# Segment memory: where grown keys are copied and turned, and which engine takes the minimum

**Profiler page.** One profiled execution on the slowest core, in us unless ns is written; L12 is line 12 of the kernel. 1 busy time (PEld: TensorE's weight loads), 2 busy tenths in 40 slices (PEclk: granted clock), 3 DMA queues, 4 the chain that ended last, 5 costly groups with the idle time before them and its releaser, 6 DMA issues. The chain is left out here.

```text
span 2517.8 us, 42962 instructions
## 1 busy us (share of the span) xinstructions
PE 2043.0 (81%) x12301; PEld 1650.8 (66%) x12301; DVE 1518.1 (60%) x4088; ACT 1205.0 (48%) x3384; POOL 678.1 (27%) x943
## 2 busy tenths in 40 slices
PE   2689998696588789998599699999999557888976
PEld 1466666596477656666498477777777436777763
DVE  6688884413477678884421555555554446777873
ACT  1155553221277145554221466666664226766751
POOL 0133333132155123334132000000003104554531
PEclk6799999798699689999799799999999779999997
DMA  0000000695111000001497100000000011111101
GB/s 24 30 26 25 25 30 25 220 331 197 37 28 24 25 28 25 25 23 34 151 316 247 53 14 13 12 12 12 21 1 26 24 41 39 43 27 42 35 1 40
DMA packets 128250, 148.12 MB, mean 59 GB/s; under 512 B 15046, under 2 KB 91372, under 8 KB 128108
## 3 DMA queue, kind: packets, MB, share of 16 engines
q1 hardware_dynamic: 121516, 132.30, 17.0%
q0 software_dynamic: 4416, 12.06, 1.3%
q10 hardware_dynamic: 2176, 2.10, 0.2%
HBM read 108.93 MB, written 11.27 MB: 48 GB/s over the span
## 5 line engine op out<-in xcount | busy, mean ns | idle before, releaser
L1918 POOL TENSOR_TENSOR prob<-prob,share 128x256 f32<-128x256 f32 (+3 forms) x384 | 253.9, 667 | 282.1 <-DVE share L2053 277.6
L889 POOL TENSOR_TENSOR prob<-prob,share 128x128 f32<-128x128 f32 (+3 forms) x256 | 184.3, 720 | 356.0 <-DVE share L934 355.5
L1965 ACT ACTIVATE prob<-ps,shift 128x256 f32<-128x256 f32 (+3 forms) x384 | 191.6, 499 | 46.1 <-DVE shift L2046 39.0
L2061 DVE TENSOR_TENSOR pt_lo<-ps,pt_hi 128x256 fp32r<-128x256 f32 (+3 forms) x384 | 173.9, 453 | 65.6 <-ACT pt_hi L1976 56.1
L1976 ACT ACTIVATE pt_hi<-ps 128x256 fp32r<-128x256 f32 (+3 forms) x384 | 157.5, 410 | 97.1 <-PE ps L2140 96.6
L991 ACT ACTIVATE pt_hi<-ps 128x128 fp32r<-128x128 f32 (+3 forms) x256 | 112.4, 439 | 189.0 <-PE ps L1046 188.9
L2140 PE MATMUL ps<-ident,prob 128*128 128x128 f32 x864 | 163.8, 281 | 40.9 <-DVE pt_lo L2061 30.2
L2046 DVE TENSOR_REDUCE shift<-ps 128x1 f32<-128x256 f32 (+3 forms) x384 | 172.3, 449 | 31.4 <-PE ps L2130 31.0
L1035 PE MATMUL ps<-kt,qt 128*128 (+4 forms) x512 | 182.8, 440 | 0.0
L1584 PE MATMUL ps<-xt,up 128*128 128x128 f32 x1472 | 176.3, 280 | 0.0
L1584 PEld LDWEIGHTS ps<-xt,up 128*128 128x128 f32 x1472 | 172.8, 196 | 0.1
(11 more groups left out here) (446 smaller groups left out, 5737.8 us busy)
## 6 DMA issues: line engine op xcount, KB each, us to landing
up<-in_L_ffn_w SPq DMA_DIRECT2D x92, 512.0 KB, 6.8
dn<-in_L_ffn_w SPq DMA_DIRECT2D x46, 512.0 KB, 5.3
queries_in<-u SPq DMA_DIRECT2D x96, 128.0 KB, 2.3
keys_in<-u SPq DMA_DIRECT2D x80, 64.0 KB, 2.0
at<-in_L_ffn_wq SPq DMA_DIRECT2D x32, 128.0 KB, 2.2
vg_hi<-v_hi SPq DMA_DIRECT2D x16, 256.0 KB, 2.7
vg_lo<-v_lo SPq DMA_DIRECT2D x16, 256.0 KB, 2.9
given<-rows SPq DMA_DIRECT2D x4, 1024.0 KB
```

The source lines that it names most:

```text
L889: nc.gpsimd.tensor_tensor(prob[:, d, 0:keys(n)], prob[:, d, 0:keys(n)], share[:, d, :].to_broadcast([P, keys(n)]), ALU.mult).then_inc(p_no ...
L1918: nc.gpsimd.tensor_tensor(prob[:, d, 0:keys], prob[:, d, 0:keys], share[:, d, :].to_broadcast([P, keys]), ALU.mult).then_inc(p_normed, 1)
L1965: nc.scalar.activation(prob[:, n % PDEEP, 0:keys], ps[:, SB + n % SDEEP, 0:keys], ACT.Exp, bias=shift[:, n % SDEEP, :], accum_out=total[:, ...
L2061: V.tensor_tensor(pt_lo[here], ps[:, TB + n % 2, 0:keys].rearrange("p (k q) -> p k q", q=P), pt_hi[here].bitcast(F32), ALU.subtract).then_ ...
```

**Timings so far.**

- median of 3 runs: 2521.64 us
- the profiled execution's own time: 2519.51 us
- its span in the trace: 2517.8 us
- mean granted TensorE clock: 0.908
- busy share: PE, DVE, ACT, POOL: 81%, 60%, 48%, 27%
- one turn of the middle (1598.5 to 1659.5 us), 61.0 us: busy PE, DVE, ACT, POOL: 57.75, 31.02, 40.95, 4.52 us
- granted clock in that stretch: 0.97

**Task.**

```python
B, S, D = (2, 512, 256); H, DK, DV = (16, 128, 128); SEG = 64
def step(carry, seg):
    mem, z = carry
    qq, kk, vv = seg
    sigma_q = jax.nn.elu(qq) + 1.0
    scores = jnp.einsum('bhsk,bhtk->bhst', qq, kk) / scale
    scores = jnp.where(causal_mask, scores, -jnp.inf)
    att_dot = jax.nn.softmax(scores, axis=-1) @ vv
    att_mem = sigma_q @ mem / (sigma_q @ z)
    sigma_k = jax.nn.elu(kk) + 1.0
    delta = vv - sigma_k @ mem / (sigma_k @ z)
    mem_new = mem + jnp.einsum('bhsk,bhsv->bhkv', sigma_k, delta)
    z_new = z + sigma_k.sum(axis=-2, keepdims=True).transpose(0, 1, 3, 2)
    att = beta * att_mem + (1.0 - beta) * att_dot
    return (mem_new, z_new), att.reshape(Bsz, SEG, H * DV) @ Wo
```

**Modification.** GpSimd copies the grown keys of a chain (a multiplication by 1.0) into the prob buffer with their halves swapped, 2 copies of 128 x 256 per chain, and signals kept; TensorE then turns whole 128 x 128 blocks, 4 per chain instead of 8 half blocks. The growth function's minimum is taken by VectorE (below) out of PSUM, after ScalarE's plain copy of the same bank (qk_saved), and ScalarE takes the exponential of it. VectorE's order is below(n + 1), then sigma(n).

```diff
--- before.py
+++ after.py
@@ -2336,6 +2336,8 @@
             v = st.sb("v", [P, BATCH, TPB, HP, P])
             sk = st.sb("sk", [P, CH, TPB, P])
             prob = st.sb("prob", [P, 2, SEQ])
+            one = st.sb("one", [P, 1])
+            keys_kept = prob[:, :, :].rearrange("p n (j r s) -> p n j r s", j=TPB, r=2)
             pt = st.sb("pt", [P, 2, SEQ])
             shift = st.sb("shift", [P, 2, TPB])
             total = st.sb("total", [P, 2, TPB])
@@ -2346,8 +2348,9 @@
             recall = st.sb("recall", [P, CH, TPB, P])
             w_hi_ready, w_ready = st.sem("w_hi_ready"), st.sem("w_ready")
             proj_done, neg_ready, grown_ready = st.sem("proj_done"), st.sem("neg_ready"), st.sem("grown_ready")
+            qk_saved = st.sem("qk_saved")
             proj_used, v_done, v_saved = st.sem("proj_used"), st.sem("v_done"), st.sem("v_saved")
-            sk_turned, sk_saved = st.sem("sk_turned"), st.sem("sk_saved")
+            sk_turned, sk_saved, kept, one_set = st.sem("sk_turned"), st.sem("sk_saved"), st.sem("kept"), st.sem("one_set")
             recalled = [st.sem(f"recalled{g}") for g in range(HP)]
             delta_ready = [st.sem(f"delta_ready{g}") for g in range(HP)]
             updated = [st.sem(f"updated{g}") for g in range(HP)]
@@ -2384,7 +2387,24 @@
 
             @block.gpsimd
             def _(pool):
+                nc.gpsimd.memset(one[:, :], 1.0).then_inc(one_set, 1)
+                pool.wait_ge(one_set, 1)
+
+                def keep(turn, first, z):
+
+                    pool.wait_ge(proj_used, NPROJ * turn + 2 * z + 2)
+                    if z >= 2:
+                        pool.wait_ge(sk_turned, CH * turn + z - 1)
+                    elif not first:
+                        pool.wait_ge(pt_done, CH * turn)
+                    for r in range(2):
+                        last = nc.gpsimd.tensor_tensor(keys_kept[:, z % 2, :, r, :], sig[:, z, :, 2 - r, :],
+                                                       one[:, :].unsqueeze(2).to_broadcast([P, TPB, SEG]), ALU.mult)
+                    last.then_inc(kept, 1)
+
                 def emit(turn, first, last):
+                    for z in range(CH):
+                        keep(turn, first, z)
                     for z in range(CH):
                         pool.wait_ge(share_ready, CH * turn + z + 1)
                         view = prob[:, z % 2, :].rearrange("p (j k) -> p j k", j=TPB)
@@ -2406,13 +2426,12 @@
 
                     for n in range(NPROJ):
                         act.wait_ge(proj_done, NPROJ * turn + n + 1)
+                        A(qk[:, n // 2, n % 2, :], ps[:, AT[n % NB], :], ACT.Identity,
+                          scale=SCALE if n % 2 else 1.0).then_inc(qk_saved, 1)
+                        act.wait_ge(neg_ready, NPROJ * turn + n + 1)
                         if not (first and n < 2):
                             act.wait_ge(proj_used, NPROJ * turn + n - 1)
-                        A(neg[:, n % 2, :], ps[:, AT[n % NB], :], ACT.Relu, scale=-1.0).then_inc(neg_ready, 1)
-
-                        A(qk[:, n // 2, n % 2, :], ps[:, AT[n % NB], :], ACT.Identity, scale=SCALE if n % 2 else 1.0)
-                        act.wait_ge(neg_ready, NPROJ * turn + n + 1)
-                        A(grown[:, n % 2, :], neg[:, n % 2, :], ACT.Exp, scale=-1.0).then_inc(grown_ready, 1)
+                        A(grown[:, n % 2, :], neg[:, n % 2, :], ACT.Exp).then_inc(grown_ready, 1)
                     for n in range(BATCH * TPB):
                         b, j = n // TPB, n % TPB
                         act.wait_ge(v_done, BATCH * TPB * turn + n + 1)
@@ -2422,6 +2441,7 @@
                           ACT.Identity).then_inc(v_saved, 1)
 
                     def exponent(z):
+                        act.wait_ge(sk_turned, CH * (turn + 1))
                         act.wait_ge(shift_ready, CH * turn + z + 1)
                         if not (first and z < 2):
                             act.wait_ge(pt_done, CH * turn + z - 1)
@@ -2505,7 +2525,17 @@
                         V.tensor_scalar(sk[:, z, :, :], ps[:, DB if z % 2 else TB, :].rearrange("p (j d) -> p j d", j=TPB),
                                         -1.0, None, ALU.mult).then_inc(sk_saved, 1)
 
+                    def below(n):
+                        dve.wait_ge(proj_done, NPROJ * turn + n + 1)
+                        if not (first and n < 2):
+                            dve.wait_ge(grown_ready, NPROJ * turn + n - 1)
+                        dve.wait_ge(qk_saved, NPROJ * turn + n + 1)
+                        V.tensor_scalar(neg[:, n % 2, :], ps[:, AT[n % NB], :], 0.0, None, ALU.min).then_inc(neg_ready, 1)
+
+                    below(0)
                     for n in range(NPROJ):
+                        if n + 1 < NPROJ:
+                            below(n + 1)
                         sigma(n)
                         if n % 2 and n > 2:
                             save_keys(n // 2 - 1)
@@ -2589,20 +2619,14 @@
                         last.then_inc(proj_done, 1)
 
                     def turn_keys(z):
-                        pe.wait_ge(proj_used, NPROJ * turn + 2 * z + 2)
+                        pe.wait_ge(kept, CH * turn + z + 1)
                         if z >= 2:
                             pe.wait_ge(sk_saved, CH * turn + z - 1)
                         elif not first:
                             pe.wait_ge(scaled, CH * turn)
                         for j in range(TPB):
-                            for r in range(2):
-                                out = ps[r * SEG:(r + 1) * SEG, DB if z % 2 else TB, j * P:(j + 1) * P]
-                                if r or j == 0:
-
-                                    last = T.matmul(out, sig[:, z, j, 2 - r, :], core.ident[:, :], start=True, stop=True,
-                                                    skip_group_check=True)
-                                else:
-                                    last = T.transpose(out, sig[:, z, j, 2 - r, :], core.ident[:, :])
+                            last = T.transpose(ps[:, DB if z % 2 else TB, j * P:(j + 1) * P],
+                                               keys_kept[:, z % 2, j, :, :].rearrange("p r s -> p (r s)"), core.ident[:, :])
                         last.then_inc(sk_turned, 1)
 
                     for n in range(NPROJ):
```

**Predicted.** The prediction took a chain of waits through all engines to replace TensorE as the pace of the projections; 2.2 + 1.2 - 1.9 = +1.5 us a turn, times 8, gave +12 us. It forecast 2533 us, range 2519 to 2544.

**After the run.** The edit cost 0.89% of the run time.

| | before | after |
|---|---|---|
| median | 2522.14 us (4 runs, 2521.53 to 2525.68) | 2545.31 us (4 runs, 2542.25 to 2548.2) |
| ratio of the times | | 1.0089, 95% interval 1.0071 to 1.0106 |
| the profiled execution's own time, its span | 2519.51, 2517.8 us | 2548.2, 2546.4 us |
| mean granted TensorE clock | 0.908 | 0.905 |

The change makes the kernel about 22 us slower (0.0089 of 2520 us). The profiled execution is the longest of the four, so its trace shows some us more than the median.

The account below looks back on a forecast made before the run.

Parts of the forecast that it names:

- the ring: Projections of a turn: chain through all engines between turns of keys, 5.7 us a lap, 0.6 longer than before, twice a turn.
- The start of a turn: Projections 0 to 2: VectorE's passes and the copies follow one another, about 7.1 us, so projection 4 starts 2.2 us later.
- The gain among the value projections: Value projections: chain 3's turn of keys, with whole transposes, gives back 1.7 to 1.9 us a turn.
- The chain's +12 us: Whole kernel: 2.2 + 1.2 - 1.9 = +1.5 us a turn, times 8 turns.
- The segment steps stay as they are: Segment steps of a turn: claimed unchanged, with no term in the sum.
- The way to the other side: Projections: handovers overlap and copies end before TensorE comes; pairs at about 3.9 us, 1.2 less each, kernel near 2505 us.

**Why the prediction was right in its direction and wrong in its size.**

**The main cause.** The changed kernel takes 2545.31 us in place of 2522.14 because its waits close a ring, and because TensorE's clock falls inside that ring. VectorE takes the minimum of the next projection ahead of the growth of this one. So the growth of a chain's keys waits for a projection that TensorE computes only after it has turned the keys of the chain before, and the ring closes. Its longer lap costs some 9 us, and the clock some 14 us (worked out below). With the order on VectorE alone turned round, the kernel took 2509.69 us beside 2518.4 us before; with the minimum given back to ScalarE and the rest of the change kept, 2486.77 us; with the minimum alone and nothing of the rest, 2568.73 us beside 2519.27 us. The first two are faster than the kernel before, the last 2.1% slower. With all of the change kept and only TensorE's turns of chains 0 to 2 put one projection later, which opens the ring at its other end, it took 2505.54 us.

**The ring: right, 0.2 us too long.** The prediction named this ring and gave one lap of it, two projections, 5.7 us against 5.09 before. At full clock, with TensorE kept busy by matmuls that nothing reads, it measured 5.50 us, so the two laps of a turn cost 0.8 us and not 1.2. Its parts held as well: minimum 0.69 us (0.68 forecast), two GpSimd copies 1.18 us (1.22).

**The start of a turn: right.** Projection 4, the first one behind a turn of keys, was to start 2.2 us later. Reckoned from VectorE's second memset of store, which opens a turn, it starts 1620.87 - 1613.48 = 7.39 us into the turn, against 1606.40 - 1601.23 = 5.17 us before: 2.2 us.

**The gain among the value projections: right, at the low end.** The turn of chain 3's keys was to give back 1.7 to 1.9 us, and the sum used 1.9; at full clock the part of a turn behind the projections measured 44.97 - 43.24 = 1.73 us less. These three terms together, forecast as +1.5 us a turn, came to (18.45 - 15.35) - 1.73 = +1.4 us when TensorE's clock was kept up.

**The clock: the step that failed.** The sum had no term for TensorE's clock, and took every duration from a stretch of before at full clock. It forecast a TensorE that waits in the projections and didn't ask what the waiting does to it. In the changed kernel TensorE idles 4.00 us in one piece, then, about 1 us later, the granted clock is 0.50 (1.2 in place of 2.4 GHz) for 3.4 us, and what runs then is the projection that the ring waits for: that lap took 6.28 us in place of 5.50. In four of the seven later turns the grant falls again in the next lap: GpSimd's copies of chains 0, 1 and 2 start at 1486.90, 1493.88 and 1501.03 us in one such turn, 6.98 and 7.15 us apart. With useless matmuls that filled the idle stretches and put nothing on the path, the projection part of a turn fell from a mean of 20.73 to 18.4 us, and the kernel to 1.0034 of the time before (1.0019 to 1.005), from 1.0089 (1.0071 to 1.0106). So of the 22 us, about 0.0055 x 2520 = 14 us are the clock and about 9 us the ring. By the two intervals the 14 can be 8 to 20 us and the 9 can be 5 to 13; the two traces, with 2.3 us less in the projections of each of 8 turns, have 18 us there, but that of the changed kernel is of its slowest run. The forecast was +11 us and a range up to 2544 us; the measured median is 2545.31 us. The chain's +12 us lies within its interval; the term that was missing, the clock's, is about as large or larger.

The Trainium skill, "TensorE: Matmul & The Clock Gate", Part 1, says that the array drops to half rate after TensorE has been idle and comes back after sustained work. This case's trace agrees in the turn shown, with the 4.00 us of idling, the grant of 0.50 behind it, and 1.00 again after 3.4 us with TensorE busy throughout. Other stretches of idling, told in the last section, show that the length of one stretch alone doesn't decide it.

**"The segment steps stay as they are": not quite.** Their work is the same, but their clock isn't. Take the part of a turn behind the projections. Before, the grant fell for a few us in 4 of the 7 such parts that the trace shows whole, and after in 3 of 7, one of them at a turn where it hadn't fallen before; in two of the three it cost more (2.6 and 4.1 us) than in any before (1.7 us). That takes less than 0.3 us a turn back from the gain: 45.86 - 44.39 = 1.47 us are saved on average, in place of 1.73.

**The way to the other side that the prediction named** was pairs of projections at VectorE's pace of about 3.9 us, and the kernel near 2505 us. That pace came when the ring was opened on TensorE: 1.98 us for each projection, and the kernel took 2505.54 us. That the total agrees so well is in part luck. There TensorE still waited 1.65 us for the first copy, and projection 4 started 3.65 us into the turn, earlier than the 5.17 us of before, where the way named kept it 2.2 us later than before. In the changed kernel the condition, that the copies end before TensorE comes to them, didn't hold among the projections: TensorE waited 4.00, 1.27 and 2.12 us for them in the turn shown.

**What to carry to other kernels.**

Work taken "ahead" on an in-order engine puts whatever stands behind it behind a later product of another engine; follow the semaphores (the signals by which engines wait for each other) round once, and if the chain returns to where it began, its length is the pace. Where a change makes TensorE wait for several us at once, add a term for the clock: price the work behind the wait at the rows of 1.2 GHz, and see whether that work is itself on the chain. And time the parts of a combined change alone: here the copies and whole transposes alone made the kernel 1.3% faster, and the minimum alone made it 2.1% slower.

**What the runs showed of the hardware that wasn't expected.**

How long TensorE stood idle in one stretch didn't settle whether its granted clock fell. In the changed kernel stretches of 3.81 to 4.02 us came once in each turn after the first, and the grant fell to 0.50 within about 1 us of the end of each. In four of these seven turns it fell again within 0.4 us of the end of the next stretch, of 1.83 to 1.97 us; in the other three, with 1.27, 2.05 and 2.06 us, it didn't. With VectorE's order turned round, it fell around the end of stretches of 2.73 to 2.90 us in six turns, and stayed at 1.00 in the projections of the seventh, which has the longest:

```profile
1787.82 0.65 PE L2628 MATMUL ps<-ident,prob 128*128 128x128 f32 x4 [2.92 <-POOL prob L2401]
```

With the minimum alone it fell up to 2.3 us after the end of stretches of 2.52 to 2.76 us. It stayed at 1.00 in projections after the first turn where the longest stretches were 1.26 us (the copies alone) and 1.68 us (TensorE's turns of keys put later).

It also fell with no long stretch. In the kernel before (stretch, length, busy us of PE, PEclk, DMA share, GB/s):

```profile
1632.00:1634.00 2.00, 1.57 (x13) 0.91 0.00 0
1634.00:1636.00 2.00, 2.00 (x11) 0.50 0.00 0
```

TensorE was busy 1.37 us of the 2 us ahead of these, and its longest idle stretch there was 0.59 us. The same steps in the turn before, with nearly the same busy times (1.36 and 1.57 us), kept 1.00, and the part of a turn behind the projections took 44.96 us there and 46.61 us here. So turns with the same program differ by 1.65 us through the clock alone.
